# A two-layer graph network on one core: set-up reordered, padding records on 128 nodes, products per tile

**Profiler page.** How to read it: one execution, slowest core, us unless ns; L and a number is a source line. 1 busy time by engine, 2 the same in 40 slices (tenths; PEclk the granted TensorE clock), 3 DMA queues, 4 the chain that set the end, 5 groups by cost and what they waited for, 6 DMA issues and landing times.

```text
span 3747.4 us, 98070 instructions
## 1 busy us (share of the span) xinstructions
PE 2974.9 (79%) x23260; PEld 2522.7 (67%) x23261; DVE 2681.1 (72%) x8884; ACT 1426.5 (38%) x5320; POOL 2570.3 (69%) x2670
## 2 busy tenths in 40 slices
PE   6999999999998677778777777667667776766765
PEld 3988888888888566666666666555555555555554
DVE  6766666666665566666666666778788788888868
ACT  2665655665666444444444444321111111111113
POOL 2777777777777777777777777047777777777750
PEclk8999999999999899999999999889999999999988
DMA  4333333333332455555555556346666666666662
GB/s 120 106 105 107 105 104 105 105 107 104 104 106 103 127 143 145 142 143 142 144 142 145 142 140 132 65 128 184 171 177 180 173 176 181 175 174 183 176 124 69
DMA packets 375748, 506.42 MB, mean 135 GB/s; under 512 B 186609, under 2 KB 234297, under 8 KB 375597
## 3 DMA queue, kind: packets, MB, share of 16 engines
q0 software_dynamic: 98736, 234.36, 24.3%
q1 hardware_dynamic: 207465, 178.27, 17.0%
q10 hardware_dynamic: 69520, 93.50, 7.2%
HBM read 345.52 MB, written 160.33 MB: 135 GB/s over the span
## 4 chain that ended last, share of the span: by engine, by line
issue 28%; POOL 19%; DVE 17%; SPq 16%; DMA 12%; PE 4%; DVEq 4%; POOLq 0%; ACT 0%; ACTq 0%
POOL ring L604 16%; SPq L455 9%; SPq L406 6%; DMA records<-edge_records 5%; DVE acc L1361 5%; DMA ring<-scaled_nodes,gather_idx 4%; DVE onehot_w L1329 3%; DVE ring L1336 3%; POOL rows_by_source L589 2%; DVEq L406 2%; DVE product L1352 2%; PE bank L1725 2%; DVE product L1347 1%; PE bank L1679 1%; DMA rows_by_source<-ring,scatter_idx 1%
## 5 line engine op out<-in xcount | busy, mean ns | idle before, releaser
L623 POOL DMA_INDIRECT ring<-scaled_nodes,gather_idx x880 | 852.2, 968 | 423.8 <-issue 411.8
L589 POOL DMA_INDIRECT rows_by_source<-ring,scatter_idx x880 | 862.5, 980 | 300.5 <-issue 222.3
L1552 PE MATMUL bank<-rel_parts,acc 125*128 125x258 bf16 x7920 | 960.8, 274 | 101.3 <-DVE acc L1114 100.1
L604 POOL DMA_INDIRECT ring<-in_x_dram,gather_idx x880 | 834.9, 949 | 296.6 <-issue 283.3
L1552 PEld LDWEIGHTS bank<-rel_parts,acc 125*128 125x128 bf16 x7920 | 756.2, 98 | 246.6 <-DVE acc L1114 141.2
L1725 PE MATMUL bank<-product,onehot_w 128*128 128x257 f32 x1760 | 495.3, 405 | 358.4 <-DVE product L1347 350.8
L1725 PEld LDWEIGHTS bank<-product,onehot_w 128*128 128x128 f32 x1760 | 310.0, 196 | 452.7 <-issue 422.4
L1361 DVE TENSOR_TENSOR acc<-acc,bank 128x257 f32 x880 | 372.1, 423 | 109.6 <-PE bank L1725 29.3
L1198 DVE TENSOR_TENSOR acc<-acc,bank 128x129 f32 x880 | 255.1, 290 | 262.7 <-PE bank L1615 173.5
L874 ACT CAST gather_idx<-records 128x4 int32 (+1 forms) x220 | 43.3, 197 | 1008.7 <-DMA ring<-scaled_nodes,gather_idx 1008.7
L1708 PE MATMUL bank<-rel_parts,ring 125*128 125x257 bf16 x2640 | 375.5, 278 | 0.2 <-DVE ring L1336 0.2
(11 more groups left out here) (207 smaller groups left out, 4195.2 us busy)
## 6 DMA issues: line engine op xcount, KB each, us to landing
ring<-early_relation_rows SPq DMA_DIRECT2D x220, 387.0 KB, 3.8
ring<-rows_by_source SPq DMA_DIRECT2D x220, 325.0 KB
early_relation_rows<-product ACTq DMA_DIRECT2D x220, 258.0 KB
early_relation_rows<-product ACTq DMA_DIRECT2D x220, 129.0 KB
records<-edge_records SPq DMA_DIRECT2D x880, 2.0 KB
rows_by_source<-ring,scatter_idx POOLq DMA_INDIRECT x880
ring<-in_x_dram,gather_idx POOLq DMA_INDIRECT x880
ring<-scaled_nodes,gather_idx POOLq DMA_INDIRECT x880
```

Source lines behind the costliest of these rows:

```text
L589: pool.indirect_dma_start(row_dram, bass.IndirectOffsetOnAxis(ap=scatter_idx[m][:, s:s + 1], axis=0), out_rows[m][:, s * W0:(s + 1) * W0], ...
L604: pool.indirect_dma_start(xg[q][:, s * H:(s + 1) * H], None, x_halves, bass.IndirectOffsetOnAxis(ap=gather_idx[q][:, s:s + 1], axis=0)).th ...
L623: pool.indirect_dma_start(hg[q][:, s * W1:(s + 1) * W1], None, h_dram, bass.IndirectOffsetOnAxis(ap=gather_idx[q][:, s:s + 1], axis=0)).th ...
L1552: mm = pe.matmul(banks[t][:, 0:W1], early_onehot[q][:, c0:c0 + P], rel_part[part][:, k * W1:(k + 1) * W1], start=(part == 0 and k == 0), s ...
```

**Starting point.**

| | before |
|---|---|
| median of 3 runs | 3755.49 us (3752.39 to 3759.91) |
| the profiled execution | 3749.41 us, span 3747.4 us |
| busy: PE, PEld, DVE, ACT, POOL | 2974.9, 2522.7, 2681.1, 1426.5, 2570.3 us |
| chain that ended last, largest parts | issue 28%, POOL 19%, DVE 17%, SPq 16%, DMA 12% |
| first scatter on POOL | 93.30 us |
| forward loop, by POOL | 93.3 to 1224 us |
| backward loop, by POOL | 1228 to 2357 us |
| edge loop of layer 1, by POOL | 2474 to 3633 us |

**Task.**

```python
# layer 0
x_fwd = segment_sum(w * x[dst, :128], src) / max(deg_src, 1)
x_bwd = segment_sum(w * x[src, 128:], dst) / max(deg_dst, 1)
x = layernorm(x + concat(x_fwd, x_bwd))
# layer 1
m = clifford_linear(x[src] * rel[edge_type], msg_w, msg_b)
m = m * sigmoid(rel[edge_type] @ gate_w.T + gate_b)
m = m * max(deg_src[src] * deg_dst[dst], 1) ** -0.5
agg = segment_sum(m, dst)
x = layernorm(x + clifford_linear(x + agg, upd_w, upd_b))
```

**Patch.**

- Loads: relation table and gate weights are loaded ahead of edge weights and types; the load of x waits for the destinations too.
- The four record fields are copied into place by ScalarE instead of GpSimd. The comparison of neighbours for the sortedness check moves to VectorE, and the check's sum is taken after mask 36 (read after mask 38).
- The tile tables are spread with bf16 operands: the block base in one matmul, the block start as the sum of three bf16 parts, for one output row. ScalarE copies the tile base out.
- 8 instead of 16 source masks stand ahead of the tables.
- The folding of the weight matrices moves from the set-up to the end of the backward loop. The two zero fills of the accumulators, one operation each, one in the set-up and one behind the forward loop, become four quarters each, one of each behind each of the last four forward groups.
- A padding record names source node 0 to 127 by its row, where all named node 0.
- In the edge loop the product of three tiles, one operation of 774 columns, becomes three operations of 257, and TensorE waits for each by itself.

```diff
@@ -59,7 +59,8 @@
     HALF = EC // 2
-    SRC_FIRST = 16
+    SRC_FIRST = MASKS
+    CHECK_AT = 36
@@ -153,7 +155,7 @@
         pos_i = work_a.bitcast(I32)
-        in_block = acc1[0:NBX, 9 * EC:9 * EC + T]
+        in_block = acc1[0:NBX, 9 * EC:9 * EC + T // 2].bitcast(BF16)
@@ -212,7 +214,7 @@
         assert HALF + RK * W1 <= 2 * EC
-        fold_bank = bank[2]
+        fold_bank, both_bank, bias_bank = bank[6], bank[7], bank[5]
@@ -423,13 +426,13 @@
             sp.dma_start(src_i, as_rows(src)).then_inc(src_in, 16)
+            sp.dma_start(tiles(rel_sb[0:RT, :], RK), rel.rearrange("(k p) c -> p k c", p=RT)).then_inc(rel_in, 16)
+            sp.dma_start(gate_wb[:, :], gate_w.broadcast_to([P, C])).then_inc(rel_in, 16)
+            sp.dma_start(gate_bb[:, :], gate_b.rearrange("(a b) -> a b", b=1).broadcast_to([P, 1])).then_inc(rel_in, 16)
...
             sp.dma_start(nodes[0:LAST, (NB - 1) * C:NB * C], x[(NB - 1) * P:N, :]).then_inc(x_tail_in, 16)
-            sp.dma_start(tiles(rel_sb[0:RT, :], RK), rel.rearrange("(k p) c -> p k c", p=RT)).then_inc(rel_in, 16)
-            sp.dma_start(gate_wb[:, :], gate_w.broadcast_to([P, C])).then_inc(rel_in, 16)
-            sp.dma_start(gate_bb[:, :], gate_b.rearrange("(a b) -> a b", b=1).broadcast_to([P, 1])).then_inc(rel_in, 16)
@@ -526,31 +529,23 @@
             pool.memset(pad_rec[:, 0:1], float(2 * NBX * P)).then_inc(const_iota, 1)
-            pool.memset(pad_rec[:, 1:4], 0.0).then_inc(const_iota, 1)
+            pool.iota(pad_rec[:, 1:2], pattern=[[1, 1]], base=0, channel_multiplier=1,
+                      allow_small_or_imprecise_dtypes=True).then_inc(const_iota, 1)
+            pool.memset(pad_rec[:, 2:4], 0.0).then_inc(const_iota, 1)
...
             pool.memset(rel_out[0:RT, :], 0.0).then_inc(rel_zero, 1)
-            pool.wait_ge(const_iota, 8)
+            pool.wait_ge(const_iota, 9)
...
-            rec_fields = rec4.rearrange("p (c f) -> p f c", f=4)
-            pool.wait_ge(dst_in, 32)
-            pool.tensor_copy(rec_fields[:, 0, :], dst_i).then_inc(rec_built, 1)
-            pool.wait_ge(dst_blocks_ready, 1)
-            pool.tensor_tensor(work_b[:, 0:EC - 1], block_bf[:, 0:EC - 1], block_bf[:, 1:EC], ALU.subtract).then_inc(descents_ready, 1)
-            pool.wait_ge(src_in, 16)
-            pool.tensor_copy(rec_fields[:, 1, :], src_i).then_inc(rec_built, 1)
...
                                    gate_wb[0:RT, :].rearrange("p (c b) -> p b c", b=B4), ALU.mult).then_inc(gate_terms, 1)
-            pool.wait_ge(edges_in, 32)
-            pool.tensor_copy(rec_fields[:, 2, :], wgt_f).then_inc(rec_built, 1)
-            pool.tensor_copy(rec_fields[:, 3, :], typ_i).then_inc(rec_built, 1)
@@ -628,12 +623,19 @@
+            act.wait_ge(dst_in, 32)
...
                           x[0:(NB - 1) * P, :].rearrange("(b p) c -> p b c", p=P)).then_inc(x_in, 16)
+            rec_fields = rec4.rearrange("p (c f) -> p f c", f=4)
+            act.copy(rec_fields[:, 1, :], src_i).then_inc(rec_built, 1)
+            act.copy(rec_fields[:, 0, :], dst_i).then_inc(rec_built, 1)
             act.wait_ge(descents_ready, 1)
-            act.activation(work_c[:, 0:EC - 1], work_b[:, 0:EC - 1], ACT.Relu, bias=0.0, scale=1.0,
+            act.activation(work_c[:, 0:EC - 1], work_b[:, 0:EC - 1], ACT.Copy, bias=0.0, scale=1.0,
                            accum_out=cum[0:ER, NBX + 1:NBX + 2]).then_inc(disorder_counted, 1)
+            act.wait_ge(edges_in, 32)
+            act.copy(rec_fields[:, 2, :], wgt_f).then_inc(rec_built, 1)
+            act.copy(rec_fields[:, 3, :], typ_i).then_inc(rec_built, 1)
@@ -652,28 +654,12 @@
-            act.wait_ge(weights_in, 16 * (2 * B4 * B4 + 2))
-            for m in range(2):
-                for o, c in ((0, 3), (1, 2), (2, 3)):
-                    p0, c0 = (o % 2) * CB, (2 * m + o // 2) * C + c * CB
-                    act.mul(w_nat[p0:p0 + CB, c0:c0 + CB], w_nat[p0:p0 + CB, c0:c0 + CB], -1.0).then_inc(negated, 1)
-            act.copy(upd_bias[:, :].rearrange("p (c b) -> p b c", b=B4),
-                     bias_raw[:, :].rearrange("p (b c) -> p b c", b=B4)).then_inc(upd_bias_ready, 1)
+            act.wait_ge(tables_spread, 1)
+            for k in range(2):
+                act.copy(tile_base[:, k * (T // 2):(k + 1) * (T // 2)], bank[4 + 2 * k][:, 0:T // 2]).then_inc(tile_base_ready, 1)
...
                 act.copy(rel_part[k], rel_rest).then_inc(rel_split, 1)
-            act.wait_ge(folded, 1)
-            for k in range(2):
-                act.copy(upd_t[:, k * C:(k + 1) * C].rearrange("p (c b) -> p b c", b=B4),
-                         fold_bank[:, k * C:(k + 1) * C].rearrange("p (b c) -> p b c", b=B4)).then_inc(fold_ready, 1)
-            act.wait_ge(folded, 2)
-            act.copy(both_t[:, :], fold_bank[:, :]).then_inc(fold_ready, 1)
-            act.wait_ge(folded, 3)
-            act.copy(msg_bias[:, :], fold_bank[:, 0:C]).then_inc(fold_ready, 1)
-            act.wait_ge(tables_ready, 2)
-            act.wait_ge(rec_written, 16)
-            act.activation(src_sum, iota_part[:, 0:1].broadcast_to([P, NBX * W0]), ACT.Copy, bias=0.0, scale=0.0
-                           ).then_inc(src_sum_zero, 1)
@@ -767,12 +753,23 @@
                     forward(k, m)
+            quarter = NBX * W0 // DEEP
+            zero = iota_part[:, 0:1].broadcast_to([P, quarter])
+            act.wait_ge(tables_ready, 2)
+            act.wait_ge(rec_written, 16)
+            act.wait_ge(src_counted, 1)
...
                 forward(ROUNDS - 1, m, last=True)
+                act.activation(src_sum[:, m * quarter:(m + 1) * quarter], zero, ACT.Copy, bias=0.0, scale=0.0).then_inc(src_sum_zero, 1)
+                act.activation(acc0[:, m * quarter:(m + 1) * quarter], zero, ACT.Copy, bias=0.0, scale=0.0).then_inc(acc0_zero, 1)
             keep_forward(ROUNDS - 1, DEEP - 1)
-            act.wait_ge(src_counted, 1)
-            act.activation(acc0[:, :], iota_part[:, 0:1].broadcast_to([P, NBX * W0]), ACT.Copy, bias=0.0, scale=0.0
-                           ).then_inc(acc0_zero, 1)
+            act.wait_ge(weights_in, 16 * (2 * B4 * B4 + 2))
+            for m in range(2):
+                for o, c in ((0, 3), (1, 2), (2, 3)):
+                    p0, c0 = (o % 2) * CB, (2 * m + o // 2) * C + c * CB
+                    act.mul(w_nat[p0:p0 + CB, c0:c0 + CB], w_nat[p0:p0 + CB, c0:c0 + CB], -1.0).then_inc(negated, 1)
+            act.copy(upd_bias[:, :].rearrange("p (c b) -> p b c", b=B4),
+                     bias_raw[:, :].rearrange("p (b c) -> p b c", b=B4)).then_inc(upd_bias_ready, 1)
@@ -822,6 +819,14 @@
             act.activation(root_dst[:, :], deg_dst[:, :], ACT.Sqrt).then_inc(root_dst_ready, 1)
+            act.wait_ge(folded, 1)
+            for k in range(2):
+                act.copy(upd_t[:, k * C:(k + 1) * C].rearrange("p (c b) -> p b c", b=B4),
+                         fold_bank[:, k * C:(k + 1) * C].rearrange("p (b c) -> p b c", b=B4)).then_inc(fold_ready, 1)
+            act.wait_ge(folded, 2)
+            act.copy(both_t[:, :], both_bank[:, :]).then_inc(fold_ready, 1)
+            act.wait_ge(folded, 3)
+            act.copy(msg_bias[:, :], bias_bank[:, 0:C]).then_inc(fold_ready, 1)
@@ -941,19 +946,20 @@
             link(dve.memset(cum[0:ER, NB:NB + 2], float(EC)))
-            dve.wait_ge(const_iota, 8)
+            dve.wait_ge(const_iota, 9)
...
             dve.tensor_scalar(upto_bf[:, :], iota_free[:, :], iota_part[:, :], None, ALU.is_le).then_inc(const_done, 1)
-            link(dve.tensor_scalar(starts[0:NBX, 7:8], iota_part[0:NBX, :], float(P), None, ALU.mult))
+            link(dve.tensor_scalar(start_bf[0:NBX, 3:4], iota_part[0:NBX, :], float(P), None, ALU.mult))
...
             dve.wait_ge(dst_blocks_ready, 1)
+            dve.tensor_tensor(work_b[:, 0:EC - 1], block_bf[:, 0:EC - 1], block_bf[:, 1:EC], ALU.is_gt).then_inc(descents_ready, 1)
@@ -972,6 +978,11 @@
                     link(dve.tensor_copy(src_block_bf, src_shift))
+                if b == CHECK_AT + 2:
+                    dve.wait_ge(disorder_summed, 1)
+                    link(dve.tensor_copy(cum[0:1, NBX + 1:NBX + 3], bank[5][0:1, 0:2]))
+                    dve.tensor_scalar(disorder[:, :], cum[0:1, NBX + 1:NBX + 2], cum[0:1, NBX + 2:NBX + 3], float(E), ALU.add,
+                                      ALU.min).then_inc(disorder_set, 1)
@@ -983,10 +994,6 @@
                                           op0=ALU.mult, op1=ALU.add))
-            dve.wait_ge(disorder_summed, 1)
-            link(dve.tensor_copy(cum[0:1, NBX + 1:NBX + 3], bank[5][0:1, 0:2]))
-            dve.tensor_scalar(disorder[:, :], cum[0:1, NBX + 1:NBX + 2], cum[0:1, NBX + 2:NBX + 3], float(E), ALU.add,
-                              ALU.min).then_inc(disorder_set, 1)
@@ -994,6 +1001,10 @@
             link(dve.tensor_scalar(below_next, iota_t[0:NBX, :], starts[0:NBX, 6:7], None, ALU.is_lt))
+            for k in range(3):
```

(78 more changed lines are left out.)

**Effect.** The edit saved 1.1% of the run time.

The changed kernel takes 3712.42 us (3706.99 to 3714.67), 1.1% less than before: the ratio is 0.9886, 95% interval 0.9874 to 0.9898, about 43 us. The forecast of 3719.5 us named the right side, and the time lies inside its range.

A forecast was written before the change was run, and what follows sets the result against it. The prediction took the bound to differ by stage: source counts until the first loop, then POOL's scatter issue as that loop's pacer. 3755.5 - 20 (set-up) - 24 (padding) + 5 (products) + 3 (fills, folding) = 3719.5 us; range 3700 to 3742.

The forecast's parts named there:

- a shorter set-up: Before the first loop: earlier tables, counts and records start the loop at 62 instead of 82.4 us, a gain of 20 us.
- padding records that read 128 rows instead of one: Ends of both gather loops: 128 reads of one row cost about 13 us each; 24 of 26 us come back.
- three products in place of one: Edge loop: 0.97 us becomes some 1.1 to 1.2 us, mostly taken by DVE idle time; +5 us over 110 pairs.
- moved fills and folding: Fills among the last four groups and the folding before the node stage: +3 us.
- 13 us for each loop: End of each gather loop: slowed POOL added up with the late last landing, about 13 us.
- the gain is kept: Loop after the set-up: paced by POOL, a scatter each 1.26 us, so the 20 us gain stays.
- tables 11 us earlier: Set-up: no mask buffer waits for PE, bf16 matmuls replace f32, folding leaves; tables about 11 us earlier.
- counts at 60 us: Set-up: source counts, reduced only at 75.59 us before, expected at about 60 us.
- records at 61 us: Set-up: the record store gains only 6 us, and the first eight record loads land near 61 us.
- the loop 20 us earlier: Start of the first loop: 62 instead of 82.4 us, a gain of 20 us.
- DVE time that idle time doesn't absorb: Edge loop: DVE's 0.66 us idle per pair of groups takes most of the extra 0.3 us; +5 us booked.

The follow-up runs named there:

- the set-up alone: The changed kernel with padding records on node 0 and the three products in one operation, as before: 3735.21 us, ratio 0.9961 against the kernel before.

**Why the forecast of 3719.5 us was right, and where its terms were off.**

It was built from four terms: 20 us from a shorter set-up, 24 us from padding records that read 128 rows instead of one, 5 us lost by three products in place of one, and 3 us lost by moved fills and folding. The kernel went from 3755 to 3712 us. Measured, the set-up was worth 14 to 15 us, the padding 27 to 33, the products cost 4 to 10 and the fills about half a microsecond. The set-up was taken too high and the padding too low; that these two errors cancel is luck.

**Main cause: what the padding records read.** A tile beyond the last edge made 128 reads of one and the same row, in the backward loop and again in the edge loop of layer 1. With only that put back the kernel took 3741.2 instead of 3712.4 us, 29 us more; with only that changed the old kernel won 32 us (25 to 38). Two kernels on one chip with the new set-up and one product, which differ in nothing else, took 3735.2 and 3708.7 us, 27 us apart. With one row the last 28 gathers took 45 to 47 us, with 128 rows or with four 35 to 36, and four rows gave the whole gain, 3708.1 us. So it is 128 reads of one row that are slow, and not empty tiles or nearness.

The forecast of 24 us was 3 to 9 us too small. It counted 13 us for each loop, GpSimd's waits together with the late landing of the last gather. GpSimd's waits alone came to 11.4 us in the backward loop (46.7 against 35.3 us for the last 28 gathers) and 9.6 us in the edge loop (45.4 against 35.8). Behind them came more: from the last gather of the edge loop to the end it was 114.2 us before and 107.9 us after, and the node stage behind the backward loop took 117.0 to 117.8 us in the three kernels with one row and 111.6 to 115.8 us in the five with more. Most of the 6 us behind the edge loop is the late landing. The product of the last group starts 6.4 us after the last gather's issue is over before, and 2.1 us after:

```profile
3632.30 0.95 POOL L623 DMA_INDIRECT ring<-scaled_nodes,gather_idx  x1 [0.30 <-issue]
3639.70 0.97 DVE L1347 TENSOR_TENSOR product<-ring 128x774 f32<-128x774 f32 x1 [0.96 <-DMA ring<-scaled_nodes,gather_idx]
...
3600.02 0.95 POOL L618 DMA_INDIRECT ring<-scaled_nodes,gather_idx  x1 [0.30 <-issue]
3603.03 1.10 DVE L1359 TENSOR_TENSOR product<-ring 128x257 f32<-128x257 f32 x3
```

In all three kernels with one row it is 6.4 to 6.7 us, in the five others 1.8 to 2.8. The other 2 us lie in the stage behind the loop. There the granted clock was down before, in windows of 20 us (busy PE, PEld, DVE, ACT, POOL; clock, DMA share, GB/s):

```profile
3620.00:3640.00 20.00, 13.71 (x50) 9.13 (x50) 11.67 (x30) 0.47 (x2) 7.63 (x8) 0.67 0.94 111
3640.00:3660.00 20.00, 17.63 (x74) 13.53 (x75) 11.96 (x29) 8.39 (x25) 0.00 (x0) 0.75 0.01 1
```

After the change the windows on the two sides of the loop's end have 1.00 and 0.91. That the clock makes these 2 us was read from the rows and not tried by itself.

**Set-up: start right, "the gain is kept" only in part.** Forecast were tables 11 us earlier, counts at 60 us, records at 61 us and the loop 20 us earlier. Measured were 11 to 12 us, 61.4 us, 60.9 us, and a first scatter 21.2 us earlier. Alone, however, the new set-up was worth 15 us (9 to 20) of the time, and with the new padding and one product on both sides 14 us (3722.3 against 3708.7 us, on two chips). The step that failed is that a loop paced by POOL hands the gain through untouched. In all six kernels with the new set-up 700 gathers of the backward loop take 895 to 898 us, in both kernels with the old one 892 us. What in the set-up slows the gathers of a later loop by 5 ns each stays open; two profiles of the old set-up are few. The forward loop took 1130.7 and 1132.4 us with the old set-up and 1135.8 to 1139.0 us in five of the six kernels with the new one, but 1132.5 us in the sixth, the set-up alone. Whether the set-up lengthens it stays open too.

**What in the set-up made the 21 us.** This is read from the timelines; only the fill was tried by itself. Of 21 us, 14 are the counts. The kernel before:

```profile
37.22 6.23 PE L1464 MATMUL bank<-acc,starts 50*128 50x440 f32 x8 [2.66 <-DVE acc L997]
...
44.33 2.63 DVE L961 TENSOR_SCALAR acc<-acc 125x850 bf16<-125x850 bf16 x4 [4.83 <-PE bank L1443]
...
57.03 2.40 DVE L961 TENSOR_SCALAR acc<-acc 125x850 bf16<-125x850 bf16 x8
```

The tables' matmuls after, PE's rows alone:

```profile
36.81 0.54 PE L1476 MATMUL bank<-acc,start_bf 50*128 50x440 bf16 x1 [3.47 <-DVE acc L1008]
37.28 1.26 PE L1479 MATMUL bank<-acc,start_bf 50*1 50x440 bf16 x3
38.47 0.55 PE L1476 MATMUL bank<-acc,start_bf 50*128 50x440 bf16 x1
38.95 1.26 PE L1479 MATMUL bank<-acc,start_bf 50*1 50x440 bf16 x3
```

The masks start again at 45.6 in place of 57.0 us, since the tables' matmuls take 3.4 us of PE in place of 6.2, VectorE makes eight masks without waiting for PE where the last eight of sixteen had waited, 4.83 us for the first of them, and the folding of weights no longer stands among the counts. The other 7 us lie between the counts and the first scatter, 17.7 us before and 10.7 after; 5.6 of them are the fill, which before stood right ahead of the first record columns. In the changed kernel the same fill costs nothing even in its old place: with it put back the kernel took 3708.6 us, and ScalarE still waited 4 us for the records behind it. So its length alone doesn't say what it costs; by the timelines it cost something where it came after the counts. In the order of before it was not tried by itself.

**Products: size near, mechanism not.** The forecast booked 5 us as DVE time that idle time doesn't absorb. Three operations do take 1.10 us in place of 0.97. Total times leave it open (3712.4 with three, 3708.7 with one; 3741.2 and 3735.2 with padding on one node), but 700 gathers of the edge loop take 919.9 to 924.4 us in four kernels with three products and 913.7 to 917.5 us in four with one. Among the six kernels with the new set-up the difference is 8 us. What grows with it is POOL's own issue: 33 to 42 of the 700 last 1.15 us or more, against 7 to 14. In the changed kernel every one of the 33 overlaps one of the products, by the timelines, and with one product all 7 do; 21 of the 33 overlap no other VectorE work. Beside a product, and a little later without one:

```profile
3006.23 1.10 DVE L1359 TENSOR_TENSOR product<-ring 128x257 f32<-128x257 f32 x3 [0.19 <-DMA ring<-scaled_nodes,gather_idx]
3006.33 1.16 POOL L618 DMA_INDIRECT ring<-scaled_nodes,gather_idx  x1 [0.30 <-issue]
...
3009.05 0.95 POOL L618 DMA_INDIRECT ring<-scaled_nodes,gather_idx  x1 [0.30 <-issue]
```

The sum of the 700 issues is 675.7 to 678.5 us with one product and 679.8 to 682.6 us with three, some 4 of the 6.5 us; the rest lies in the gaps between issues. The Trainium skill, in SBUF — State Buffer, section "A bandwidth-pool intuition that's wrong (but worth ruling out)", says of a GpSimd DMA beside a VectorE `tensor_copy` that GpSimd can't write its descriptors until VectorE gives up the port that they share. The products here are `tensor_tensor` operations and the issues grow by some 0.2 us, so whether this lock is what lengthens them is not shown.

**Fills and folding: 3 us booked, about half a microsecond found.** In the last four forward groups ScalarE does two quarter fills of 1.57 us each:

```profile
1188.56 1.57 ACT L763 ACTIVATE acc<-iota_part 128x1625 f32<-128x1625 f32 x1
1190.00 1.57 ACT L764 ACTIVATE acc<-iota_part 128x1625 f32<-128x1625 f32 x1
```

The last 28 scatters of the forward loop take 36.0 in place of 35.5 us. The folding is hidden: from the reciprocal of the degrees to the first addition to the folded matrix DVE takes 8.28 us in both kernels, by the timeline.

**What to carry to other kernels.**

Look at the last slices of a loop by themselves: a DMA share that goes to 1 while GB/s and the busy time of the issuing engine fall can be a sign that something about the data, here padding that names one row, is slow; four distinct rows were enough here. A term taken off the set-up is worth what the last of several parallel chains loses, so check what becomes the last one: the same 5.6 us operation stood on the path with its whole length in one order, by the timeline, and cost nothing in the other, by a run. A change that moves the total by less than its interval can still be judged where its loop can be timed by itself in several kernels.

**What the runs showed of the hardware.**

- Gathers of 128 records that all name one row: in the kernel before, the last four groups of four tiles in both loops went from POOL's 5.0 us a group to 7.0 to 8.4 us, with the DMA share at 0.94 to 1.01. With four neighbouring rows the last 28 gathers took 35.2 and 36.2 us, as with 128 rows (35.3 and 35.8).
- VectorE and GpSimd hold each other up for whole operations, and one of them can wait through many of the other's. In the changed kernel a GpSimd subtraction that takes 2.14 us elsewhere took 8.86 us beside VectorE's masks. It started when VectorE had just begun 24 masks, 0.29 us apart; the 25th, otherwise 0.37 us long, took 2.31 us, and the subtraction ended 0.2 us before it. So it seems to have stood for 6.7 us until it got its turn, and then to have held VectorE for its own 2.1 us. With the fill in the set-up the VectorE operation of 0.61 us took 2.56 us behind the GpSimd one. The changed kernel's timeline:

```profile
45.61 7.05 DVE L967 TENSOR_SCALAR acc<-acc 125x850 bf16<-125x850 bf16 x24
45.80 8.86 POOL L571 TENSOR_TENSOR product<-product,rel_parts 125x1032 f32<-125x1032 f32 x1 [1.16 <-ACT rel_parts L662]
52.59 2.31 DVE L967 TENSOR_SCALAR acc<-acc 125x850 bf16<-125x850 bf16 x1
```

  The same pair stands in the kernel with padding on one node (10.01 us, and a mask of 2.31 us) and in the one with four (9.99 us, and 2.31 us). The Trainium skill, SBUF — State Buffer, section Terms, says of the port pair shared by the two that the loser is blocked for the full instruction. The mask of 2.31 us and the operation of 2.56 us agree with it. Which of the two engines was first differed between executions of the same set-up code, and in the one with the late VectorE operation the masks behind it began 2.7 us later.
